# Two-block kernel, one core: the first batch's norm, modulation and first attention put ahead of the bias tables, which are turned beside its experts

## The chip, the core and the metric

One NeuronCore of a Trainium2 chip runs the whole program. The metric is the time of the device in microseconds (us), here as the median of three runs. The engines are TensorE (PE in the profile; PEld is its weight loading), VectorE (DVE), ScalarE (ACT), GpSimd (POOL) and SyncE (SP, whose queue issues the DMA transfers). Each engine runs its own program in order, and the programs meet at semaphores.

## The reference, cut to what matters

The input x is 8 batches of 512 tokens with 128 features. Two blocks are applied; each has a modulation (six vectors per batch from a small product), an attention, and a feed-forward part.

```python
x = L0_attn_x                                             # (8, 512, 128)
mod = (_silu(L0_c) @ L0_wmod).reshape(8, 6, 1, -1)
sa, ca, ga, sb, cb, gb = (mod[:, i] for i in range(6))
ga = (2 * (ga >= 0) - 1) * jnp.maximum(jnp.abs(ga), 0.25)  # gb likewise
h = _layernorm(x, axis=-1) * (1 + ca) + sa
x = x + ga * _L0_attn_ref(h)          # causal, 16 heads of 8, q = k = v = h
h = _layernorm(x, axis=-1) * (1 + cb) + sb
x = x + gb * _L0_ffn_ref(h, ...)      # 32 routed experts (8 chosen), one shared
mod = (_silu(L1_c) @ L1_wmod).reshape(8, 6, 1, -1)        # ga, gb limited as above
h = _layernorm(x, axis=-1) * (1 + ca) + sa
x = x + ga * _L1_attn_ref(h, ...)     # causal, 16 heads of 8, projections, a bias by distance
h = _layernorm(x, axis=-1) * (1 + cb) + sb
x = x + gb * _L1_ffn_ref(h, ...)      # six layers of windowed attention and a gated feed-forward
```

The bias by distance of the second block's attention is `rel_pos_table[clip(i - j + 255)]`, one value per head and distance. Only that attention uses it.

## The kernel before

The program has three parts, one after the other: `blocks` (both modulations, the first attention, the experts and the second attention), `local_layers` (the six layers) and `last_sum`. The change touches `blocks` alone. Five functions there hold the programs of the engines: `sync_program`, `tensor_program`, `scalar_program`, `vector_program` and `gpsimd_program`. Nothing schedules them; the order of an engine is the order in which the code is written, and a wait stands wherever a semaphore is waited for.

For batch 0 the stages run one after another with nothing beside them: the first attention (`attention(0, 0, None)`), then `beside_second(0, u)` (outputs, second norm, routing), then `experts(0)`. From there on the stages of two batches are interleaved: `attention(1, 0, 0)`, `attention(0, 1, 1)`, `experts(1)` and so on. The first attention has 64 units (16 heads in 8 pairs, 4 query tiles each). For a unit PE makes scores, DVE adds the causal table and takes the maximum (`maxima`), ACT takes the exponential, PE transposes the probabilities, and DVE or ACT copies them to one of six tiles `PT` (`copy_probabilities`, three units later). `experts(b)` is a loop over 16 pairs of experts and the shared one, 17 steps `e`; each has one spreading product (`weight`), two products of 512 columns (`up`) and one (`down`) on PE, one activation on ACT and two multiplications on DVE.

What comes ahead of the first attention of batch 0, in the kernel before:

- `sync_program` issues the first x and 25 small loads. All engines wait for all 25 (`s_c`, line 286 of PE and likewise on the others).
- DVE and ACT form the silu (lines 641 to 649), PE makes the modulations twice, in columns (line 284) and in rows (line 287). DVE keeps the columns in `MODT` (lines 652, 655), copies the rows (658) and limits the gates (664 to 671). The rows lie in the `PT` tiles.
- SP stores the rows and the bias row `EB`, waits for both, and loads the bias tables back with shifted addresses into `PT` 0 to 3, 1 MB each (line 250); then come the loads of the gates (254).
- PE multiplies each head's table by a flipped identity (`FLIP`, line 296) into two PSUM banks in turn, and DVE copies it to `BIAS1` (line 937), 16 times. `BIAS1` is read first in `attention(0, 1, 1)`.
- DVE takes the statistics of batch 0 (lines 675, 680), POOL the deviation (974, 976), DVE the norm (685), PE transposes it (302), ACT applies the modulation (542), POOL masks it per pair of heads (970), and the scores start (319).

## Time and profile before

| | us |
|---|---|
| median of three runs | 5291.13 (5290.58 to 5292.35) |
| time of the profiled execution | 5289.32 |
| its span | 5287.3 |
| first scores of batch 0, from the span's start | 84.39 |
| last values of that attention end | 151.6 |
| last product of batch 0's experts ends | 228.8 |

All times in the rows are counted from the span's start. A row of the timeline gives the start, the duration and, in brackets, how long the engine had been idle before it and who ended that. The whole program is in one chain, so the question for a stage is which engine sets its length.

### The profile page before, as it was taken

The page shows a single profiled execution, that of the slowest core. Times are in us where ns is not written, and L with a number is a line of the kernel's source. Part 1 is how long each engine was busy: PE and PEld are TensorE (multiplying, and loading weights), DVE is VectorE, ACT ScalarE, POOL GpSimd, SP SyncE. Part 2 cuts the span into 40 slices and gives each one's busy share as a digit, 9 for nine tenths or more (in the row PEclk, how much of TensorE's full clock was granted, in tenths as well). Part 3 has the DMA queues.
Part 4 walks back from the last instruction along what each step waited for, and adds up shares of the span by engine and source line. Part 5 has one row for each costly group of instructions (what it writes and reads, how often), then busy time and mean ns, then how long its engine had stood idle before and what let it go on. Part 6 is the DMA issues. An engine that isn't in the chain of part 4 may idle for free. (4 is left out here: it accounts for less than half of the span.)

```text
span 5287.3 us, 175307 instructions
## 1 busy us (share of the span) xinstructions
PE 4880.4 (92%) x73203; PEld 3045.5 (58%) x73398; DVE 4016.9 (76%) x7817; ACT 3243.0 (61%) x4650; POOL 1948.2 (37%) x1177
## 2 busy tenths in 40 slices
PE   5899999999999699999999999999999999999996
PEld 2344444444444366666666666666666666666664
DVE  3566665665665588888888888888888888888887
ACT  2365564565464466666666666666666666666664
POOL 0001001101000355555545554555555454555543
PEclk8999999999999899999999999999999999999998
DMA  2000000000000221212212221221211221121113
GB/s 89 3 3 10 7 3 7 9 3 7 8 3 5 75 51 46 50 45 69 48 46 48 66 50 46 48 68 46 50 46 46 68 48 46 46 71 46 46 47 89
DMA packets 227361, 212.51 MB, mean 40 GB/s; under 512 B 78235, under 2 KB 195758, under 8 KB 225310
## 3 DMA queue, kind: packets, MB, share of 16 engines
q1 hardware_dynamic: 226590, 201.36, 15.1%
q8 instruction: 590, 9.67, 0.8%
q14 instruction: 181, 1.48, 0.1%
HBM read 66.93 MB, written 18.94 MB: 16 GB/s over the span
## 5 line engine op out<-in xcount | busy, mean ns | idle before, releaser
L1806 POOL TENSOR_TENSOR l_ROT<-l_ROT,l_T 128x1024 f32<-128x1024 f32 x392 | 920.1, 2363 | 1337.4 <-DVE l_T L1629 1337.4
L1812 POOL TENSOR_TENSOR l_ROT<-l_ROT,l_RN 128x1024 f32<-128x1024 f32 x390 | 733.8, 1902 | 298.7 <-ACT l_RN L1544 290.1
L589 ACT ACTIVATE b_PR<-b_SPO,b_NB 128x128 f32<-128x128 f32 (+3 forms) x1024 | 549.1, 560 | 304.3 <-DVE b_NB L896 301.2
L896 DVE CUSTOM_DVE_ANT_0 b_SPO<-banks,b_BIAS 128x128 f32<-128x128 f32 (+3 forms) x1024 | 481.8, 486 | 323.9 <-PE banks L319 323.4
L1495 ACT ACT_TABLE_LOAD x438 | 562.0, 1283 | 12.6 <-issue 4.8
L1620 DVE TENSOR_TENSOR l_ROT<-banks,l_ROPE 128x1024 f32<-128x1024 f32 x392 | 470.6, 1200 | 127.1 <-ACT l_SQ L1505 126.0
L1629 DVE TENSOR_TENSOR l_T<-banks,l_ROPE 128x512 f32<-128x512 f32 x784 | 500.2, 680 | 0.0
L329 PEld LDWEIGHTS banks<-w_ident,b_PR 128*128 128x128 f32 x2560 | 282.7, 142 | 361.3 <-ACT b_PR L589 205.5
L1635 DVE TENSOR_REDUCE l_SS<-l_SQ 128x16 f32<-128x1024 f32 x392 | 473.5, 1208 | 0.0
L329 PE MATMUL banks<-w_ident,b_PR 128*128 128x128 f32 x2560 | 451.3, 292 | 22.4 <-ACT b_PR L589 15.4
L1505 ACT ACTIVATE l_SQ<-banks 128x1024 f32<-128x1024 f32 x392 | 398.2, 1016 | 92.0 <-PE banks L1278 89.5
L1375 PE MATMUL banks<-l_WO,l_OT 128*128 128x128 f32 x3088 | 381.4, 277 | 56.9 <-ACT l_OT L1537 56.9
L1375 PEld LDWEIGHTS banks<-l_WO,l_OT 128*128 128x128 f32 x3088 | 359.9, 192 | 68.6 <-ACT l_OT L1537 68.6
L1511 ACT ACTIVATE l_VA<-banks 128x1024 f32<-128x1024 f32 x196 | 200.6, 1024 | 321.8 <-PE banks L1294 321.8
L1286 PE MATMUL banks<-l_WQKV,l_XS 128*128 128x512 f32 x784 | 379.8, 607 | 15.7 <-DVE l_PR L1651 15.1
L1278 PE MATMUL banks<-l_WQKV,l_XS 128*128 128x512 f32 x784 | 383.7, 612 | 7.2 <-issue 4.9
L1294 PE MATMUL banks<-l_WQKV,l_XS 128*64 128x512 f32 x1568 | 384.1, 605 | 5.5 <-issue 1.9
L1360 PE MATMUL banks<-l_VA,l_PT 64*32 64x64 f32 x12416 | 339.8, 225 | 19.0 <-issue 19.0
L1331 PEld LDWEIGHTS banks<-l_KT,l_QT 64*32 64x32 f32 x24960 | 273.4, 105 | 143.2 <-issue 140.8
L1360 PE MATMUL banks<-l_VB,l_PT 64*32 64x64 f32 x12416 | 334.1, 224 | 10.7 <-issue 10.7
L1331 PE MATMUL banks<-l_KT,l_QT 64*32 64x64 f32 x24960 | 319.2, 225 | 11.4 <-issue 11.1
L1647 DVE TENSOR_REDUCE l_MX<-banks 128x16 f32<-128x1024 f32 x195 | 237.9, 1220 | 111.9 <-PE banks L1331 110.4
(198 smaller groups left out, 9344.1 us busy)
## 6 DMA issues: line engine op xcount, KB each, us to landing
l_VB<-l_VA SPq DMA_DIRECT2D x784, 128.0 KB, 2.3
l_XA<-scratch_x_work SPq DMA_DIRECT2D x51, 256.0 KB, 3.0
l_XR<-scratch_x_work SPq DMA_DIRECT2D x49, 256.0 KB, 3.4
scratch_x_work<-l_XO SPq DMA_DIRECT2D x48, 256.0 KB, 2.3
l_WQKV<-in_Wqkv SPq DMA_DIRECT2D x7, 1536.0 KB
l_XL<-l_XRES SPq DMA_DIRECT2D x193, 32.0 KB
l_XL<-l_XRES SPq DMA_DIRECT2D x193, 31.8 KB
b_PT<-scratch_ebrow SPq DMA_DIRECT2D x4, 1024.0 KB, 9.5
```

Source lines behind the costliest of these rows:

```text
L329: last = pe.transpose(TP[u % 3][:, 128 * kt:128 * kt + 128], PR[u % NS][:, 128 * kt:128 * kt + 128], ident)
L589: act.activation(PR[u % NS][:, 0:n], SP_[u % NS][:, 0:n], ACT.Exp, bias=NBI[u % NS][:], scale=-1.0)\
L896: ve.tensor_tensor_reduce(out=SP_[u % NS][:, 0:n], in0=SC[u % NS][:, 0:n], in1=bias, scale=-1.0, scalar=3e38, op0=ALU.add, op1=ALU.min, ac ...
L1331: last = pe.matmul(bank(S_AT + r)[32 * w:32 * w + 32, 64 * p:64 * p + 64], QT[rows, p, 32 * w:32 * w + 32], KT[rows, p, 128 * j + 32 * w:1 ...
L1360: last = pe.matmul(bank(O_AT + r)[32 * w:32 * w + 32, 64 * p:64 * p + 64], PT[rows, p, 32 * w:32 * w + 32], v, start=True, stop=True)
L1375: last = pe.matmul(bank(O_AT)[:, 0:D], OT[:, p, :], WO[par][:, p, :], start=(p == 0), stop=(p == PAIRS - 1))
L1495: act.activation(WARM[:, n:n + 1], ONE[:], (ACT.Sqrt, ACT.Exp, ACT.Gelu)[n])
L1620: ve.tensor_tensor(ROT[t % 2][:, i, :].rearrange("p (h d) -> p h d", d=LD), two(at).rearrange("p r (h d) -> p (r h) d", d=LD), ROPE[par][: ...
L1629: ve.tensor_tensor(dst[:, :, a, :], src[:, :, 1 - a, :], ROPE[par][:, t % TT, 2 * i + 1, 32 * a:32 * a + 32].unsqueeze(1).broadcast_to([12 ...
L1635: ve.tensor_reduce(SS[:, LH * i:LH * i + LH], SQ[:, i, :].rearrange("p (h d) -> p h d", d=LD), AX.X, ALU.add)\
L1806: pool.tensor_tensor(x, x, T2[:, i, :], ALU.add).then_inc(done("ad"), 1)
L1812: pool.tensor_tensor(x, x, RN[:, LH * i:LH * i + LH].unsqueeze(2).broadcast_to([128, LH, LD]), ALU.mult).then_inc(done("nr"), 1)
```

## The change

It reorders what comes ahead of the first attention, and moves the turning of the bias tables into batch 0's experts.

- The loads are split over three semaphores: `s_c0` (modulation weights and conditions, 4 loads, issued first), `s_c1` (what the first attention reads, 5 loads) and `s_c` (the other 16, waited for after the first attention).
- DVE takes the statistics of batch 0 first, then the silu, the modulation columns, the norm, the modulation rows, and starts the attention. The bias row is made at unit 14 of that attention and the gate rows at unit 16. POOL's deviation precedes its wait for the loads.
- SP stores the bias row and the rows during the attention, loads the gates, and loads the bias tables after the last values of the attention. The rows lie in `PT` 4 and 5, so the copies of heads 4 and 5 wait for both stores, as does ACT's first copy into `OG`, where the bias row lies.
- PE turns one head at each step `e` from 1 to 16 of `experts(0)`, through one bank (`P[1]`), and DVE copies it at the end of the same step. `FLIP` lies in `X[1]` now.
- Two semaphores of the deviation are merged into one.

The diff, cut to its core:

```diff
-        for dst, src in small:
-            sp.dma_start(dst, src).then_inc(s_c, 16)
+        for dst, src in modulation:
+            sp.dma_start(dst, src).then_inc(s_c0, 16)
+        for dst, src in first:
+            sp.dma_start(dst, src).then_inc(s_c1, 16)
+        for dst, src in small:
+            sp.dma_start(dst, src).then_inc(s_c, 16)
+        sp.wait_ge(s_eb, 2)
+        sp.dma_start(dr["ebrow"], EB).then_inc(s_mw, 16)
         sp.wait_ge(s_ms, 8)
         sp.dma_start(dr["rows"].rearrange("r b d -> b r d"), MR).then_inc(s_mw, 16)
-        sp.wait_ge(s_eb, 3)
-        sp.dma_start(dr["ebrow"], EB).then_inc(s_mw, 16)
         sp.wait_ge(s_mw, 32)
...
+        gates(0)
+        sp.wait_ge(s_gl, 32)
+        gates(1)
+        wait(sp, "a0_pv", 0, NG)
         e = dr["ebrow"]
         for i in range(NG):
...
             sp.dma_start(PT[i][:], src).then_inc(s_bl, 16)
...
+        if b == 0 and a == "a0_" and h in (4, 5) and qt in (0, TT // 2):
+            eng.wait_ge(s_mw, 32)
...
     def tensor_program(pe):
-        pe.wait_ge(s_c, 16 * (NC - 2))
+        pe.wait_ge(s_c0, 16 * NC0)
...
-        pe.wait_ge(s_bl, 16 * NG)
-        for h in range(GH):
-            if h >= 2:
-                pe.wait_ge(s_bf, h - 1)
-            pe.matmul(P[6 + h % 2], FLIP, PT[h // HPG][:, h % HPG, :], start=True, stop=True).then_inc(s_bt, 1)
+        def flip(h):
+            if h == 0:
+                pe.wait_ge(s_bl, 16 * NG)
+            else:
+                pe.wait_ge(s_bf, h)
+            pe.matmul(P[1], FLIP, PT[h // HPG][:, h % HPG, :], start=True, stop=True).then_inc(s_bt, 1)
...
                 beside_experts(b - 1, b + 1, e)
+                if b == 0 and e:
+                    flip(e - 1)
             follow()
             down(b, EP)
+            if b == 0:
+                pe.wait_ge(s_bf, GH)
...
+        pe.wait_ge(s_ms, 1)
         turn(0, "a0_", XN0, P[0])
+        pe.wait_ge(s_ms, 4)
+        pe.wait_ge(s_c1, 16 * NC1)
         attention(0, 0, None, False, None, nothing)
+        pe.wait_ge(s_c, 16 * NC)
...
+        def keep_bias(h):
+            ve.wait_ge(s_bt, h + 1)
+            ve.tensor_copy(BIAS1[:, h, :], P[1]).then_inc(s_bf, 1)
...
+                    if b == 0 and u == 14:
+                        bias_rows()
+                    elif b == 0 and u == 16:
+                        gate_rows()
...
                 if n < nbatch:
                     next_head(n, e)
-
-        for h in range(GH):
-            ve.wait_ge(s_bt, h + 1)
-            ve.tensor_copy(BIAS1[:, h, :], P[6 + h % 2]).then_inc(s_bf, 1)
-        ve.wait_ge(s_bf, GH)
-        for e in range(EP):
+                if b == 0 and e:
+                    keep_bias(e - 1)
+
+        for e in range(7):
             next_head(0, e)
+        silu()
+        modulation_columns()
+        next_head(0, 9)
+        modulation_rows()
+        ve.wait_ge(s_c1, 16 * NC1)
         attention(0, 0, None)
+        ve.wait_ge(s_c, 16 * NC)
```

Three places show what stands where. A row is one group of instructions: its number on the engine, the line, the operation and its tiles.

DVE at its start, before: modulation rows, gates, the 16 copies of the turned tables, then statistics and norm.

```order
7 L655 TENSOR_SCALAR b_MODT<-b_MODT 128x2x8 x2
8 L658 COPY b_PT<-banks 8x384 x4
9 L664 TENSOR_SCALAR b_PT<-b_PT 8x512
10 L665 SCALAR_TENSOR_TENSOR b_PT<-b_PT 8x512
11 L667 TENSOR_SCALAR b_PT<-b_PT 8x512
12 L668 TENSOR_SCALAR b_PT<-b_PT 8x128
13 L669 COPY b_PT<-b_PT 8x128
14 L671 SCALAR_TENSOR_TENSOR b_PT<-b_PT 8x512
15 L937 COPY b_BIAS<-banks 128x512 x16
16 L675 BN_STATS b_ST<-b_XNEXT 128x6 x4
17 L680 BN_AGGR b_MV<-b_ST 128x2 x4
18 L685 TENSOR_SCALAR b_WM<-b_XNEXT,b_MV,b_RD 128x128 x4
```

DVE at its start with the change.

```order
1 L703 BN_STATS b_ST<-b_XNEXT 128x6 x4
2 L708 BN_AGGR b_MV<-b_ST 128x2 x4
3 L660 TENSOR_SCALAR b_CE<-b_CE 128x16
4 L662 RECIPROCAL b_CE<-b_CE 128x16
5 L664 TENSOR_TENSOR b_SIL<-b_CE,b_CT 128x16
6 L668 COPY b_MODT<-banks 128x96
7 L671 TENSOR_SCALAR b_MODT<-b_MODT 128x2x8 x2
8 L713 TENSOR_SCALAR b_WM<-b_XNEXT,b_MV,b_RD 128x128 x4
9 L676 COPY b_PT<-banks 8x384 x4
10 L924 ISA b_SPO,b_NB<-banks,b_BIAS 128x128
```

The statistics come first, the norm follows the modulation columns at once, and gates and bias copies are gone from here.

DVE in the first attention with the change, from the last maxima of head 3 to those of the first units of head 4 (the function `maxima` is one custom instruction and a read of its accumulator).

```order
56 L924 ISA b_SPO,b_NB<-banks,b_BIAS 128x128
57 L924 ISA b_NB 128x1
58 L688 TENSOR_SCALAR b_PT<-b_PT 8x512
59 L689 SCALAR_TENSOR_TENSOR b_PT<-b_PT 8x512
60 L691 TENSOR_SCALAR b_PT<-b_PT 8x512
61 L692 TENSOR_SCALAR b_PT<-b_PT 8x128
62 L693 COPY b_PT<-b_PT 8x128
63 L695 SCALAR_TENSOR_TENSOR b_PT<-b_PT 8x512
64 L924 ISA b_SPO,b_NB<-banks,b_BIAS 128x128
65 L924 ISA b_NB 128x1
```

Before, the same two maxima stand next to each other.

```order
63 L896 ISA b_SPO,b_NB<-banks,b_BIAS 128x128
64 L896 ISA b_NB 128x1
65 L896 ISA b_SPO,b_NB<-banks,b_BIAS 128x128
66 L896 ISA b_NB 128x1
67 L896 ISA b_SPO,b_NB<-banks,b_BIAS 128x256
```

Six instructions of the gate rows now stand between the maxima of units 16 and 17.

PE in `experts(0)`, steps 1 and 2, before (485 is `weight`, 468 and 471 `up`, 491 `down`).

```order
107 L485 MATMUL banks<-b_PT,b_SELC 128x512 x2
108 L468 MATMUL banks<-b_HT,b_WG 128x512
109 L471 MATMUL banks<-b_HT,b_WU 128x512
110 L491 MATMUL banks<-b_PT,b_WD 128x512
111 L485 MATMUL banks<-b_PT,b_SELC 128x512
112 L468 MATMUL banks<-b_HT,b_WG 128x512
113 L471 MATMUL banks<-b_HT,b_WU 128x512
114 L491 MATMUL banks<-b_PT,b_WD 128x512
```

PE at the same place with the change.

```order
106 L493 MATMUL banks<-b_PT,b_SELC 128x512 x2
107 L476 MATMUL banks<-b_HT,b_WG 128x512
108 L479 MATMUL banks<-b_HT,b_WU 128x512
109 L499 MATMUL banks<-b_PT,b_WD 128x512
110 L304 MATMUL banks<-b_PT,b_X 128x512
111 L493 MATMUL banks<-b_PT,b_SELC 128x512
112 L476 MATMUL banks<-b_HT,b_WG 128x512
113 L479 MATMUL banks<-b_HT,b_WU 128x512
114 L499 MATMUL banks<-b_PT,b_WD 128x512
115 L304 MATMUL banks<-b_PT,b_X 128x512
```

One turn of a head's table (line 304) closes each step.

## Rows read from the trace of the kernel before

**Rows 1.** The page: span, and the busy time of each engine over it.

```profile
span 5287.3 us, 175307 instructions
PE 4880.4 (92%) x73203; PEld 3045.5 (58%) x73398; DVE 4016.9 (76%) x7817; ACT 3243.0 (61%) x4650; POOL 1948.2 (37%) x1177
```

**Rows 2.** Timeline, start to first scores: start, duration, engine, line, operation, [idle before <- releaser].

```profile
2.74 0.43 SPq L240 DMA_DIRECT2D b_CT<-in_c1T  x1
...
26.95 0.22 ACT L537 ACTIVATE b_CE<-b_CT 128x16 f32<-128x16 f32 x1 [24.93 <-DMA b_SELC<-in_selc]
...
28.04 2.70 PE L284 MATMUL banks<-b_SIL,b_WM 128*128 128x8 f32 x12 [28.04 <-DVE b_SIL L649]
...
38.75 0.26 DVE L652 COPY b_MODT<-banks 128x96 f32<-128x96 f32 x1 [10.86 <-PE banks L287]
39.04 0.25 DVE L655 TENSOR_SCALAR b_MODT<-b_MODT 128x16 f32<-128x16 f32 x2
39.20 1.93 DVE L658 COPY b_PT<-banks 8x384 f32<-8x384 f32 x4
41.17 0.41 DVE L664 TENSOR_SCALAR b_PT<-b_PT 8x512 f32<-8x512 f32 x1
...
43.53 0.35 SPq L242 DMA_DIRECT2D scratch_rows<-b_PT  x1
...
45.66 2.19 SPq L250 DMA_DIRECT2D b_PT<-scratch_ebrow  x4
...
60.07 16.80 PE L296 MATMUL banks<-b_PT,b_TMP 128*128 128x512 f32 x32 [21.35 <-DMA b_PT<-scratch_ebrow]
...
77.63 0.87 DVE L675 BATCH_NORM_STATS2 b_ST<-b_XNEXT 128x6 f32<-128x128 f32 x4
...
80.38 1.12 DVE L685 TENSOR_SCALAR b_WM<-b_XNEXT,b_MV,b_RD 128x128 f32<-128x128 f32 x4 [1.60 <-POOL b_RD L976]
...
84.39 1.66 PE L319 MATMUL banks<-b_HT,b_QM 64*128 64x128 f32 x8 [1.73 <-POOL b_QM L970]
```

**Rows 3.** DMA issues of the first 40 us: size, us from issue to landing.

```profile
b_SELC<-in_selc SPq DMA_DIRECT2D x1, 384.0 KB, 12.4
...
b_XNEXT<-in_x SPq DMA_DIRECT2D x1, 256.0 KB, 2.8
...
b_CT<-in_c1T SPq DMA_DIRECT2D x1, 4.0 KB, 3.4
```

**Rows 4.** Timeline: one step of batch 0's experts, PE and DVE, and the last values.

```profile
149.26 2.36 PE L342 MATMUL banks<-b_PT,b_VP 128*32 128x512 f32 x32 [0.74 <-issue]
...
191.44 1.02 PE L491 MATMUL banks<-b_PT,b_WD 128*128 128x512 f32 x2
...
192.30 0.38 PE L485 MATMUL banks<-b_PT,b_SELC 96*128 96x512 bf16 x1
...
192.60 0.69 DVE L924 TENSOR_TENSOR b_PT<-banks,b_PT 128x512 f32<-128x512 f32 x1 [1.38 <-PE banks L491]
```

**Rows 5.** Stretches: length, busy us of PE, PEld, DVE, ACT, POOL, granted clock, DMA.

```profile
78.00:84.00 6.00, 1.11 (x4) 0.71 (x4) 1.90 (x11) 0.78 (x1) 1.62 (x3) 0.68 0.00 0
...
84.39:90.05 5.66, 5.66 (x17) 2.44 (x17) 2.33 (x11) 1.60 (x4) 0.62 (x1) 0.50 0.00 1
90.05:149.20 59.15, 57.17 (x377) 28.62 (x376) 37.93 (x154) 45.59 (x95) 4.16 (x6) 1.00 0.01 1
...
183.90:227.20 43.30, 43.29 (x111) 19.30 (x111) 23.32 (x43) 9.74 (x16) 2.63 (x4) 1.00 0.00 1
```

**Rows 6.** Timeline of DVE in the first attention, around units 16 to 19.

```profile
102.02 0.28 DVE L896 CUSTOM_DVE_ANT_0 b_SPO<-banks,b_BIAS 128x128 f32<-128x128 f32 x1
...
103.10 0.42 DVE L896 CUSTOM_DVE_ANT_0 b_SPO<-banks,b_BIAS 128x256 f32<-128x256 f32 x1 [0.79 <-PE banks L319]
...
103.80 0.28 DVE L215 COPY b_PT<-banks 128x128 f32<-128x128 f32 x1
```

**Rows 7.** PE's groups by form within 90.05 to 149.20: count, busy us, mean ns.

```profile
L329 PE MATMUL banks<-w_ident,b_PR 128*128 128x128 f32 x159 | 27.6, 289 | 1.3 <-ACT b_PR L589 0.9
```

More of the change, by code:

```diff
@@ L238, in sync_program @@
+        assert (len(modulation), len(first), len(small)) == (NC0, NC1, NC)
         sp.dma_start(XNEXT[:], xin[0]).then_inc(s_x, 16)
+        for dst, src in modulation:
+            sp.dma_start(dst, src).then_inc(s_c0, 16)
+        for dst, src in first:
+            sp.dma_start(dst, src).then_inc(s_c1, 16)
         for dst, src in small:
             sp.dma_start(dst, src).then_inc(s_c, 16)
+        sp.wait_ge(s_eb, 2)
+        sp.dma_start(dr["ebrow"], EB).then_inc(s_mw, 16)
         sp.wait_ge(s_ms, 8)
@@ L259, in sync_program @@
         gates(1)
+        wait(sp, "a0_pv", 0, NG)
+        e = dr["ebrow"]
+        for i in range(NG):
+            src = bass.AP(e.tensor, e.offset + HPG * i * 640, [[1, 128], [640, HPG], [1, SEQ]])
+            sp.dma_start(PT[i][:], src).then_inc(s_bl, 16)
         wait(sp, "a0_x", 0, 1)
@@ L650, in vector_program @@
-        ve.wait_ge(s_mm, 1)
-        ve.tensor_copy(MODT[:].rearrange("p l k b -> p (l k b)"), P[0][:, 0:12 * NB]).then_inc(s_ms, 1)
-        ve.wait_ge(s_ms, 1)
-        for k in (1, 4):
-            ve.tensor_scalar(MODT[:, :, k, :], MODT[:, :, k, :], 1.0, None, ALU.add).then_inc(s_ms, 1)
-        for i in range(2):
-            for k in range(2):
-                last = ve.tensor_copy(MROW[:, i, 384 * k:384 * k + 384], P[1 + 2 * i + k][0:NB, 0:384])
-        last.then_inc(s_ms, 1)
-        ve.wait_ge(s_ms, 4)
@@ L669, in vector_program, with silu @@
-        ve.tensor_copy(MR[:, 5, :], MROW[:, 1, 3 * D:4 * D])
-        ve.wait_ge(s_ms, 7)
-        ve.scalar_tensor_tensor(mr, ms, -1.0, ma, ALU.add, ALU.mult).then_inc(s_ms, 1)
+        def silu():
+            ve.wait_ge(s_ce, 1)
+            ve.tensor_scalar(CE[:], CE[:], 1.0, None, ALU.add).then_inc(s_ce, 1)
+            ve.wait_ge(s_ce, 2)
+            ve.reciprocal(CE[:], CE[:]).then_inc(s_ce, 1)
+            ve.wait_ge(s_ce, 3)
+            ve.tensor_tensor(SIL[:], CE[:], CT[:], ALU.mult).then_inc(s_ce, 1)
@@ new lines, in modulation_columns, with modulation_rows @@
+        def modulation_columns():
+            ve.wait_ge(s_mm, 1)
+            ve.tensor_copy(MODT[:].rearrange("p l k b -> p (l k b)"), P[0][:, 0:12 * NB]).then_inc(s_ms, 1)
+            ve.wait_ge(s_ms, 1)
+            for k in (1, 4):
+                ve.tensor_scalar(MODT[:, :, k, :], MODT[:, :, k, :], 1.0, None, ALU.add).then_inc(s_ms, 1)
+        def modulation_rows():
+            for i in range(2):
+                for k in range(2):
+                    last = ve.tensor_copy(MROW[:, i, 384 * k:384 * k + 384], P[1 + 2 * i + k][0:NB, 0:384])
+            last.then_inc(s_ms, 1)
@@ L682, in normal @@
         def normal(b, a, x, tiles, mv=MV, rd=RD, xn=XN):
-            wait(ve, a + "rd", b, 1)
+            wait(ve, a + "rd", b, 2)
             for t in tiles:
@@ L973, in deviation @@
             wait(pool, a + "mv", b, TT)
-            pool.tensor_scalar(sd[:], mv[:, :, 1], EPS, None, ALU.add).then_inc(done(a + "sd"), 1)
-            wait(pool, a + "sd", b, 1)
+            pool.tensor_scalar(sd[:], mv[:, :, 1], EPS, None, ALU.add).then_inc(done(a + "rd"), 1)
+            wait(pool, a + "rd", b, 1)
             pool.tensor_tensor(rd[:], sd[:], MHALF[:], ALU.pow).then_inc(done(a + "rd"), 1)
```

88 lines of the change are left out of this document (44 added, 44 removed).

## The prediction

> **What bounds the kernel now.** The page comes first [rows 1]: PE is busy 92% of the span, but that is an average over stages, and the change touches only the first 230 us and the order in them. So the view that decides is the timeline of the beginning [rows 2], read for one thing: what each engine waits for until the first scores start at 84.39 us. Until then nothing runs beside anything. All engines wait for all 25 loads, whose last one ends ACT's wait at 26.95. Silu, modulations and their columns take until 39.29 (39.04 + 0.25). From there to 80.38, where the norm of batch 0 starts, the work is rows, gates, two stores, the loads of the bias tables (issued at 45.66, PE's wait for them ends at 60.07), 16 turns and 16 copies, and then the statistics. None of that is read by the first attention except the statistics and the norm itself. The stretches [rows 5] tell what bounds the two stages that receive the moved work: in batch 0's experts PE is busy 43.29 of 43.30 us, so work added on PE there costs its full length; in the first attention from 90.05 on it is 57.17 of 59.15, in a loop PE-DVE-ACT-PE. Both stages run alone for batch 0, and the rest of the program starts when they end, so a gain ahead of them reaches the end undiminished.
>
> **The change part by part.**
>
> *The first wait.* The engines now wait for four loads. They are issued in the same places as before, and the last of them, the second condition, was issued at 2.74 and landed 3.4 us later [rows 2, 3], at 6.14. The old wait ended with a load that took 12.4 us to land [rows 3], at 26.95. Gain 26.95 - 6.14 = 20.8 us. What the attention reads is issued directly behind, in front of the large expert weights, and has until the scores to land.
>
> *From there to the modulation columns* nothing changes: 26.95 to 39.29, or 12.3 us, so 6.14 becomes 18.5.
>
> *Between columns and norm.* Statistics (0.87 us at 77.63 [rows 2]), their combination and POOL's deviation now stand ahead of the silu and need only x, the first load, issued before the 2.74 of the condition and 2.8 us in landing [rows 2, 3]; they run while PE makes the modulations. The norm can start at 18.5 instead of 80.38. Gone from the path are 80.38 - 39.29 = 41.1 us. The modulation rows, 1.93 us [rows 2], now follow the norm on DVE; PE may not start the scores before them, but they end some 3.1 us after the columns (1.12 + 1.93) and the scores need 4.01 us from the norm's start (84.39 - 80.38 [rows 2]) for transposes, modulation and masks. So they are hidden, with 0.9 us to spare.
>
> First scores then at 84.39 - 20.8 - 41.1 = 22.5 us; **gain 61.9 us**.
>
> *The clock there.* In the old beginning the granted clock fell to 0.50, the lower of the two levels (1.2 GHz), in the pause after the turns, and the first 5.66 us of the attention ran at 0.50 [rows 5]. The new attention starts after a pause of PE behind the modulations too, with four transposes in it. If the clock is still up, half of 5.66 us is won, 2.8; I take none, since the old start had a similar pause, and keep 2.8 as the end of the range.
>
> *The turns in the experts.* A turn is two matmuls of 512 columns, like a `down`, which takes 192.30 - 191.44 = 0.86 us of PE's sequence [rows 4]. 16 of them are 13.8 us, on an engine without idle time there. DVE gets 16 copies of the size of its multiplications, 0.69 us [rows 4]; two multiplications and 1.38 us of idle time fill a step of about 2.8 us, so a step of 3.66 has room for a third operation. The wait that they add: the copy of step e stands ahead of DVE's next multiplications, and waits for the turn at the end of PE's step. After the turn DVE needs three operations, 2.1 us, and the spreading product that needs the last of them is a whole PE step later. So the bound is PE, **+13.8 us**. Below: the first turn may lie partly in PE's last idle gaps, -1. Above: the old loop took 16.8 us for its 16 turns with two banks, 1.05 each [rows 2], +3. The last copy may hold the next attention's first maxima, 0 to 0.7, hidden by ACT's work there. The tables' loads now start after the last values (149.26 + 2.36 = 151.6 in old time) and take about 14.4 us (45.66 to 60.07 [rows 2]); the first turn comes behind 183.90, where the experts' dense stretch begins [rows 5], 32 us after the last values, and if that cover were gone the price would be at most 14.4.
>
> *Bias row and gates in the attention.* At unit 16 DVE gets the gate rows: from 41.17 to the store's issue at 43.53, 2.4 us [rows 2]. Three units later its copy for head 4 waits for the stores. SP's next step in the old order began 2.13 us after the store's issue (45.66 - 43.53), which bounds the landing. In the old trace the maxima of the first units of head 4 end at 102.3 and the copy starts at 103.80 [rows 6]; with 2.4 + 2.1 behind 102.3 it starts at 106.8, 3.0 us late. Queued behind it are the next maxima, and PE waits for the copied tile and for the exponentials. The bias row adds about 0.4 (small operations, none over 0.41 [rows 2]). Upper end 3.4, all passed on; lower end 0, if DVE's idle time of 0.79 us per pair of units [rows 6] and PE's backlog take it up. Since the loop has no slack on PE I stay near the upper end less one such gap: **+2.6 us**. SP's other moved transfers (gates, next x) are queued behind these stores and the tables, and are read 30 us or more later.
>
> *Sum:* -61.9 + 13.8 + 2.6 = **-45.5 us**. The profiled execution, 5289.32 us with a span of 5287.3, becomes 5243.8; the median of the runs is 1.8 above the profiled one, so 5291.13 - 45.5 = 5245.6. This is 0.86%, four times what a measurement of this kernel can tell from no change (about 0.2%, 10.6 us).
>
> **The rivals.**
>
> *The clock stays low in the first attention* (the slower side). Before, PE had 17 us of dense turns just ahead of it. If these were what let the clock rise at 90.05, it would now stay at 0.50 through the attention: PE's 57.17 busy us [rows 5] double, and 5245.6 + 57.2 = 5303. It decides from 45.5 us, four fifths of that stretch. Against it: the clock was back at 0.50 when the attention began, 5.66 us of the attention's own work later it read 1.00, and nothing but that work lay between [rows 5]. About half of PE's busy time there is transposes, 27.6 us [rows 7]. The Trainium skill (TensorE: Matmul & The Clock Gate, Part 4: PE-mode transpose) says that transposes do not count as busy for the clock and do not bring it up; by that rule a start made mostly of transposes would stay slow, which is this rival. The trace does not bear it out for this mixture. 2%.
>
> *The turns cost nothing*, taken up by waits that I do not see: 5245.6 - 13.8 = 5232. Against it 43.29 of 43.30 [rows 5]. 4%.
>
> *The turns lock PE and DVE step by step*: PE would wait in each step for copy and multiplication after the turn, 0.69 us more, 16 times, 11 us: 5257. For it: one bank instead of two. Against it: the order of the waits above. 6%.
>
> *The early wait is not early* (the change doesn't do what it says): the four loads land together with the rest, since all share the same engines; then 20.8 us are not won, 5266. Against it: the landings of rows 3 differ by 9 us. 4%.
>
> **How the numbers follow.** Forecast 5245.6, 82%; rivals 2, 4, 6 and 4%; 2% for something unseen, most of it still faster. The forecast's ends: all gains (clock -2.8, turns -1, attention -2.6, loads -1) give 5238; all costs (turns +3, attention +0.8, last copy +0.7, loads +1) give 5251. This range leaves out the rivals and little else, so it is the range given. Faster by over 0.2% hold the forecast, all rivals but the clock's, and most of the unseen: 97%; within 1%; slower 2%.
>
> **What would show it.** Right: PE's modulations start near 7 us, the first scores near 22.5, the attention is 2 to 3 us longer than before with one long wait on DVE near unit 19, PE in `experts(0)` steps by 3.66 us without idle time, and everything behind lies 45 us earlier. Wrong: an expert step over 3.8 us with PE waiting for DVE's copy; PE waiting for the tables at the first turn; a granted clock of 0.50 past the first 6 us of the attention; or scores that wait for a load.

## The result and the profile after

| | before | after |
|---|---|---|
| time, median (lowest to highest) | 5290.85 us (5282.56 to 5292.35, 4 runs) | 5233.75 us (5228.02 to 5239.65, 4 runs) |
| profiled execution: span | 5287.3 | 5229.0 |
| first scores start | 84.39 | 20.36 |
| first scores to the last values of the first attention | 64.87 | 65.10 |
| last values to batch 0's last `down` | 78.39 | 92.78 |
| last `down` of batch 0 starts | 227.65 | 178.24 |
| the six layers begin (first load of `l_WQKV`) | 1764.23 | 1714.98 |
| first to last store of x in the layers | 3336.03 | 3327.05 |

The median is 57.1 us lower (ratio 0.9894, with its 95% interval [0.9882, 0.9906]), where 45.5 were forecast. Of all executions one, of run 8, fell in a slow state (6141.5 us) and is left out below, so that run's median is 5209.99 us where an expectation further down has 5213.1. The time lies 4 us below the range. The table, of one trace each, tells where the difference is: everything ahead of the layers gives -64.0 + 0.2 + 14.4 = -49.4 us, against the forecast -45.5, and the layers, which the change doesn't touch, give another 9.0.

The page after, beside [rows 1]: PE's busy time is much the same (this trace records 195 products more than that of before; two later ones of the change, with 73203, have 4865.1 and 4873.4), so the time was won where PE waited.

```profile
span 5229.0 us, 175513 instructions
...
PE 4896.2 (94%) x73398; PEld 3040.5 (58%) x73398; DVE 4014.4 (77%) x7817; ACT 3242.6 (62%) x4650; POOL 1948.4 (37%) x1177
```

The timeline of the start after, beside [rows 2] (start, duration, engine, line, operation, [idle before <- releaser]):

```profile
2.74 0.43 SPq L245 DMA_DIRECT2D b_CT<-in_c1T  x1
...
6.48 0.22 ACT L553 ACTIVATE b_CE<-b_CT 128x16 f32<-128x16 f32 x1 [4.47 <-DMA b_CT<-in_c1T]
...
7.55 2.70 PE L293 MATMUL banks<-b_SIL,b_WM 128*128 128x8 f32 x12 [7.55 <-DVE b_SIL L664]
...
12.84 1.87 PE L293 MATMUL banks<-b_SIL,b_WM 128*128 128x8 f32 x12
...
16.58 1.11 DVE L713 TENSOR_SCALAR b_WM<-b_XNEXT,b_MV,b_RD 128x128 f32<-128x128 f32 x4
...
20.36 1.60 PE L327 MATMUL banks<-b_HT,b_QM 64*128 64x128 f32 x8 [1.89 <-POOL b_QM L1005]
```

ACT's wait ends at 6.48 with the second condition, whose load is issued at 2.74 as before. The norm follows the modulations at 16.58, and the scores start at 20.36. One thing here was not forecast: the second dozen of modulations takes 1.87 us where the first takes 2.70. In [rows 2] the first dozen took 2.70 too, and in that trace the second took as long:

```profile
33.32 2.73 PE L284 MATMUL banks<-b_SIL,b_WM 128*128 128x8 f32 x12
```

The stretches after, beside [rows 5] (length, busy us of PE, PEld, DVE, ACT, POOL, then the granted clock, DMA share, GB/s): the cold start of the attention, the rest of it, the restart of PE behind batch 0's routing, and the experts.

```profile
20.36:24.02 3.66, 3.66 (x12) 1.61 (x12) 1.29 (x8) 1.60 (x4) 0.52 (x1) 0.53 0.95 343
24.02:85.40 61.38, 58.47 (x382) 29.03 (x381) 41.34 (x164) 45.92 (x95) 4.16 (x6) 1.00 0.06 16
115.24:119.00 3.76, 3.76 (x8) 1.73 (x9) 0.55 (x1) 1.19 (x2) 0.00 (x0) 0.50 0.00 0
122.50:178.10 55.60, 55.60 (x143) 24.53 (x141) 31.28 (x57) 9.13 (x15) 2.63 (x4) 1.00 0.00 0
```

The first attention runs at 1.00 from 24.02 on; only 3.66 us of it, in place of 5.66, are mostly at the lower level of 0.50. In the experts PE is busy without a gap, as in [rows 5], though they now hold the turns.

One step of batch 0's experts after, PE and DVE, beside [rows 4] (L499 is `down`, L304 the turn, L493 `weight`; L699 is DVE's copy of the turned table):

```profile
122.51 1.02 PE L499 MATMUL banks<-b_PT,b_WD 128*128 128x512 f32 x2
...
123.37 1.02 PE L304 MATMUL banks<-b_PT,b_X 128*128 128x512 f32 x2
...
124.23 0.38 PE L493 MATMUL banks<-b_PT,b_SELC 96*128 96x512 bf16 x1
...
124.43 0.69 DVE L699 COPY b_BIAS<-banks 128x512 f32<-128x512 f32 x1 [2.60 <-PE banks L304]
...
125.03 0.68 DVE L956 TENSOR_TENSOR b_PT<-banks,b_PT 128x512 f32<-128x512 f32 x1
...
125.75 0.69 DVE L961 TENSOR_TENSOR b_PT<-banks,b_PT 128x512 f32<-128x512 f32 x1
126.16 1.02 PE L499 MATMUL banks<-b_PT,b_WD 128*128 128x512 f32 x2
```

From `down` to `down` it is 126.16 - 122.51 = 3.65 us, and the copy stands first in DVE's row of three and ends well before PE needs the third.

DVE and SP in the first attention after, beside [rows 6] (L688 to L695 are the gate rows, L221 the copy of the next masked probabilities):

```profile
37.28 0.41 DVE L688 TENSOR_SCALAR b_PT<-b_PT 8x512 f32<-8x512 f32 x1
...
39.54 0.27 DVE L924 CUSTOM_DVE_ANT_0 b_SPO<-banks,b_BIAS 128x128 f32<-128x128 f32 x1
39.64 0.35 SPq L253 DMA_DIRECT2D scratch_rows<-b_PT  x1
...
...
41.42 0.29 DVE L221 COPY b_PT<-banks 128x128 f32<-128x128 f32 x1 [0.91 <-DMA scratch_rows<-b_PT]
```

The gate rows take DVE 39.54 - 37.28 = 2.3 us. The wait behind them is 0.91 us, ended by the store of the rows.

### The profile page after: what moved, and what is told of

It is laid out like the page before. It is cut to its first block and busy times, and to the rows that moved or that the text cites. A ratio compares the mean times of both kernels' runs of the same rounds, so it can differ in the third digit from the quotient of the medians.

```text
span 5229.0 us, 175513 instructions
## 1 busy us (share of the span) xinstructions
PE 4896.2 (94%) x73398; PEld 3040.5 (58%) x73398; DVE 4014.4 (77%) x7817; ACT 3242.6 (62%) x4650; POOL 1948.4 (37%) x1177
## 3 DMA queue, kind: packets, MB, share of 16 engines
q8 instruction: 590, 9.67, 0.8%
## 5 line engine op out<-in xcount | busy, mean ns | idle before, releaser
L337 PE MATMUL banks<-w_ident,b_PR 128*128 128x128 f32 x2560 | 450.8, 291 | 22.4 <-ACT b_PR L607 15.4
```

Of the source, the lines that this page charges most:

```text
L337: last = pe.transpose(TP[u % 3][:, 128 * kt:128 * kt + 128], PR[u % NS][:, 128 * kt:128 * kt + 128], ident)
```

## The experiments

There are two questions: are the terms of the sum what they were said to be, and where do the further 9 us in the layers come from? Runs 1 to 4 and 9 to 12 were on one chip, 5 to 8 on a second and 13 to 16 on a third; each is compared with the kernel before on its own chip, whose medians were 5284.8 (39 runs, the repetition below among them), 5292.8 (11) and 5287.3 (7).

### How much a repetition moves

> The kernel before, unchanged, as a control of what repeats. Theory A (the change is worth the 49.3 us that the trace shows ahead of the six layers, and the other 6 to 9 us of the difference are scatter of the six layers between executions): the ratio to the kernel before is 1.000 within 0.2%, single times spread over 8 us or more, and the stretch from the first store of a layer's x to the last one, 3336.0 us in the first trace, comes out differently by several us with the same code. Theory B (the layers really run faster behind the changed beginning): that stretch comes out at 3336 within 1 us again.

The kernel before, unaltered: 5283.5 us (5280.03 to 5287.56), ratio 0.9995 [0.9986, 1.0004], and 3335.2 us in the layers. Its beginning moved too: first scores at 85.29, last `down` of batch 0 at 229.89 and the layers at 1766.58.

> The changed kernel, unchanged. Theory A: over more runs the difference to the kernel before shrinks from 57 us toward 49 us (ratio 0.9907), and the stretch of the six layers, 3327.05 us in its first trace, is not the same again. Theory B: ratio stays at 0.989 and the stretch stays near 3327. Both: first scores at 20.4 us, last values at 85.5, last product of the first experts at 178.2.

The change, unaltered: 5232.01 us (5225.88 to 5240.92), ratio 0.9905 [0.9890, 0.9920]. On this chip the five executions of the change have a median of 5232.9, 51.9 below the 39 of before. So the gain is 52 to 57 us, and one kernel's executions lie up to 15 us apart. The layers took 3326.0 us again and began at 1714.59. The three runs that the forecast took as its base spread over 1.8 us and gave no idea of that.

> The changed kernel unaltered, a third time. In its two profiles so far the six layers took 3327.05 and 3326.00 us from the first to the last store of x, although the other kernels, whose layers have the same code, ran from 3325 to 3342. Theory A (the layers vary from one execution to the next, whatever the kernel): anywhere from 3325 to 3342, and it may differ from 3326.5 by several us. Theory B (the stretch belongs to the program): 3326.5 within 1.5. The part ahead of the layers should take 1712.5 to 1717.5 us by both: 49 us less than before, with the first scores at 20.3 if the rate of PE rises within the modulations, and at 22.6 if it doesn't.

5235.56 us, with 3328.5 us in the layers, which begin at 1720.46, 3 us later than the 1712.5 to 1717.5 expected. A third trace of the change, PE at the start:

```profile
7.44 2.70 PE L293 MATMUL banks<-b_SIL,b_WM 128*128 128x8 f32 x12 [7.44 <-DVE b_SIL L664]
...
12.72 2.73 PE L293 MATMUL banks<-b_SIL,b_WM 128*128 128x8 f32 x12
...
22.84 1.65 PE L327 MATMUL banks<-b_HT,b_QM 64*128 64x128 f32 x8 [1.90 <-POOL b_QM L1005]
```

Here both dozens of modulations keep the lower rate, and the scores start at 22.84, which is the forecast's 22.5. Of the three traces of the change two show the faster second dozen (scores at 20.36 and 20.20), one doesn't; of four others with the same beginning (runs 4, 5, 7, 12) one does. So these 2.3 us are decided anew in each execution. Over the pairs of traces of both kernels the layers begin 44 to 52 us earlier. The Trainium skill (TensorE: Matmul & The Clock Gate, Part 1) says that how much of a kernel's beginning runs at the low rate differs from run to run; these traces agree.

### The early wait by itself

```diff
     def scalar_program(act):
         act.wait_ge(s_c0, 16 * NC0)
+        act.wait_ge(s_c1, 16 * NC1)
+        act.wait_ge(s_c, 16 * NC)
```

> The change with the split of the loads undone: ACT's first exponential waits for all 25 loads again, everything else as in the change. Forecast's step: the loads all land near 27 us, so first scores come 20.5 us later than in the change, at 40.9, and the time is 20.5 us longer than the change. If the rise of the granted clock within the modulations (12.8 us) hangs on the time since the start rather than on PE's own work, the modulations here run at one speed from the first to the last; if they do not, they take the 10.7 us of the kernel before, and 2 us are lost on top (22.5 us).

5253.77 us (5250.23 to 5256.58), ratio 0.9941 [0.9927, 0.9954], 21.8 us above run 2. Its timeline:

```profile
24.72 1.28 ACT L555 ACT_TABLE_LOAD   x1 [24.72 <-DMA b_BO<-in_bO]
...
27.08 2.70 PE L293 MATMUL banks<-b_SIL,b_WM 128*128 128x8 f32 x12 [27.08 <-DVE b_SIL L666]
...
32.37 2.73 PE L293 MATMUL banks<-b_SIL,b_WM 128*128 128x8 f32 x12
...
42.02 1.22 PE L327 MATMUL banks<-b_HT,b_QM 64*128 64x128 f32 x6 [1.89 <-POOL b_QM L1007]
```

The modulations start at 27.08, 19.5 us later than with the change, and stay at the lower rate throughout (2.73 in the second dozen); the scores start at 42.02, 21.8 after those of run 2. So the early wait is worth 19.5 to 20.5 us, the rest of the 21.8 is the rate. In its trace the two stages behind the scores took 3.4 us more than in run 2, so that the layers began 25.1 us later than there.

### The turns

Two kernels leave the turns and their copies out (so the biases of the attentions that read the tables are not the reference's). In the first the tables are set to zero on POOL:

```diff
-                if b == 0 and e:
-                    flip(e - 1)
...
-                if b == 0 and e:
-                    keep_bias(e - 1)
...
+        pool.memset(BIAS1[:], 0.0).then_inc(s_bf, 1)
```

> The change without the turns: the 16 turns and their copies are left out and the bias tables are zeros set by POOL, so the output differs. Forecast's step (PE is the bound of the experts): the steps fall from 3.66 to 2.80 us and the time by 13.8 to 14.4 us. Rival (the turns are hidden under other waits): no difference. Rival (PE and DVE are locked step by step): 20 us or more.

5229.53 us, ratio 0.9898 [0.9883, 0.9913], only 2.5 below run 2. From the weights' transposes to the last `down` it takes 48.4 us where the change takes 63.0, so 14.6 are gone. But the way there was 6.4 us longer, and the layers took 3339.6 us, 12.5 more than in the first trace of the change. For the longer way the timeline shows why, in this kernel

```profile
99.88 6.93 POOL L1024 MEMSET b_BIAS<- 128x8192 f32 x1
99.96 7.50 DVE L711 TENSOR_SCALAR b_XN<-b_X,b_MV,b_RD 128x128 f32<-128x128 f32 x4 [1.48 <-POOL b_RD L1009]
```

and the same norm in the change:

```profile
99.18 1.11 DVE L713 TENSOR_SCALAR b_XN<-b_X,b_MV,b_RD 128x128 f32<-128x128 f32 x4 [1.48 <-POOL b_RD L1011]
```

DVE's norm starts 0.08 us after POOL's memset and ends 0.65 after it, seven times as long as otherwise, and it is on the path to the logits. The experiment had put a new cost in place of the one it took away. So a second one loads the tables into their place as they are:

```diff
-            sp.dma_start(PT[i][:], src).then_inc(s_bl, 16)
+            sp.dma_start(BIAS1[:, HPG * i:HPG * i + HPG, :], src).then_inc(s_bl, 16)
```

> The change without the turns, and without the large memset on POOL that stood on the path in r4: the tables are loaded, unturned, straight into the tile that the second attention reads, so the output differs. If PE bounds the experts, the last product of batch 0's experts ends 14.4 us earlier than in the change, at about 163.4 to 164, steps of 2.80 instead of 3.66 us, and nothing else ahead of the layers moves. Theory A (scatter of the layers): the layers' stretch lies anywhere between 3326 and 3340 us. Theory B (the layers' length belongs to the program's text): it need not be that of the change, and the total differs from the change by something else than 14.

5228.11 us, ratio 0.9879 [0.9864, 0.9893]. PE in its experts (`weight` of two steps):

```profile
131.35 0.38 PE L493 MATMUL banks<-b_PT,b_SELC 96*128 96x512 bf16 x1
...
134.14 0.38 PE L493 MATMUL banks<-b_PT,b_SELC 96*128 96x512 bf16 x1
```

A step is 134.14 - 131.35 = 2.79 us, 0.86 less than the 3.65 with a turn, 16 times 13.8. The last `down` started at 169.49 all the same, and not at 163.4 to 164: the scores came at 22.70, and from 118.54 to 127.56 the granted clock was at 0.50.

> The change without the turns, the bias tables loaded unturned (so the computation is not the reference's in the first attention biases), unaltered, a second time. First profile: 3340.99 us in the layers, scores at 22.7, layers start at 1706.17. Theory A: the layers anywhere from 3325 to 3342. Theory B: 3341.0 within 1.5.

5220.17 us. From the weights' transposes to the last `down` it took 49.0 us here, with a granted clock of 0.50 until 121.53 only, and 51.0 in run 5, against 62.9 to 63.1 in the three traces of the change: the turns cost 12 to 14 us. The old loop without them took 48.8 in the first trace of before and 51.0 in the second. The layers took 3333.4 us and not 3341.

### PE kept busy at the start

18 products of 128 columns on the identity while the first loads are under way, 6 ahead of the first norm's transposes and 6 behind them:

```diff
+        idle(18)
         pe.wait_ge(s_c0, 16 * NC0)
...
+        idle(6)
         pe.wait_ge(s_ms, 1)
         turn(0, "a0_", XN0, P[0])
+        idle(6)
```

> The change with work that nobody reads on PE: 18 products of the identity while the first loads land, 6 before and 6 behind the transposes of the first norm. If the granted clock follows PE's own work, the modulations run at the upper level from their start, 5.4 us instead of 8.6, and the first unit of the attention too, another 1 to 2 us: first scores at 17 to 17.5 instead of 20.4, last values at 81 to 82 instead of 85.5. If the clock rose at 12.8 us for a reason of its own, nothing moves, or the added products delay the modulations by up to 2 us.

PE at its start, and the stretch of its first attention:

```profile
5.83 2.17 PE L291 MATMUL banks<-w_ident 128*128 128x128 f32 x18
7.84 1.40 PE L298 MATMUL banks<-b_SIL,b_WM 128*128 128x8 f32 x12
...
17.72 0.93 PE L332 MATMUL banks<-b_HT,b_QM 64*128 64x128 f32 x8 [0.56 <-POOL b_QM L1012]
```

```profile
17.72:81.10 63.38, 60.49 (x392) 29.97 (x392) 42.55 (x172) 47.43 (x99) 4.71 (x7) 1.00 0.16 46
```

All modulations now run at the higher rate (1.40 us for a dozen), the scores start at 17.72, the attention has no stretch at 0.50 and its last values start at 81.20, 4.3 us earlier than with the change. Yet the time was 5242.08 (5238.23 to 5248.06), ratio 0.9911 [0.9896, 0.9925]. The trace says where the gain went: the layers took 3341.78 us, 15 more than with the change.

> The change with the products on PE during the first loads, unaltered, a second time. Its first profile had 3341.78 us in the layers, 15 us more than the change. Theory A: anywhere from 3325 to 3342, 3334 as the middle. Theory B: 3341.8 within 1.5, and the layers start at 1711 again.

On another chip, 5240.23 us, and the layers took 3340.47, from 1711.79 on. The 15 us came back.

### Turns in the routing pause

Six turns are put behind batch 0's first `up`, where PE waits for the routing, with ACT copying them (`GAP = 6`); ten stay in the experts:

```diff
             up(b, 0)
+            if b == 0:
+                for h in range(GAP):
+                    flip(h)
             turn_weights(b)
...
-                if b == 0 and e:
-                    flip(e - 1)
+                if b == 0 and e and GAP + e - 1 < GH:
+                    flip(GAP + e - 1)
```

> The change with 6 of the 16 turns moved to where PE waits 7.4 us for DVE's routing (108 to 115 us), into two banks, and their copies on ACT, which is idle there. Forecast's step (a turn in the experts costs its PE time): the experts have 6 turns less, 5.2 us, and the products behind the gap run at the upper clock level, 1 to 2 us more: last product of the experts 6 to 7 us earlier, at 171 to 172. Rival: the turns in the gap delay the routing's product, and the gain is below 4 us.

5231.15 us (5227.20 to 5236.02), ratio 0.9889 [0.9875, 0.9903]. PE's row of the turns, and the stretch behind the pause:

```profile
110.00 6.19 PE L308 MATMUL banks<-b_PT,b_X 128*128 128x512 f32 x12
117.62 0.42 PE L488 MATMUL banks<-w_identb,b_CB 128*96 128x128 bf16 x4 [1.43 <-DVE b_CB L859]
```

```profile
117.62:121.00 3.38, 2.52 (x10) 1.10 (x11) 1.40 (x3) 1.19 (x2) 0.00 (x0) 1.00 0.00 0
```

Last values to last `down` takes 85.4 us in place of 92.8. Six turns are 6 x 0.86 = 5.2 of the 7.4; the other 2.2 agree with the clock, which is at 1.00 behind the turns, where the change has 0.50 from 115.24 to 119.00. The last `down` starts at 173.22 and not at 171 to 172, since the scores came at 22.89 here.

> The products that keep PE busy (also 20 of them in the pause before the second norm's transposes) and 8 turns in the gap together. Sum of the parts: 4 us from the start, 6.9 us from 8 turns, 3 us from products at the upper level between 100 and 120 us: last product of the experts at about 164 instead of 178.2, and 14 us less in all than the change, if the layers take the same time.

The two edits together, with eight turns in the pause and 20 products ahead of the second norm's transposes, took 5209.99 us (5207.53 to 5220.49), ratio 0.9853 [0.9840, 0.9866]. The last `down` starts at 164.75, where 164 was expected, and the layers begin at 1700.07, 14.9 us earlier than in the first trace of the change, and take 3325.35.

> The change with PE kept busy and eight turns in the routing pause, unaltered, beside before on this chip. On the other chip it took 5213.1 against 5292.8, ratio 0.9853 [0.9840, 0.9866]; here 0.985 to 0.988 is expected, 5208 to 5222 against 5285. Its layers took 3325.35; by the theory of the text (P) 3325.4 within 2 and the same pattern of bodies (correlation 0.5 or more with its first trace), by theory A anything from 3325 to 3342 and a correlation about 0.

On a third chip 5212.07 (5210.42 to 5214.18), ratio 0.9862 [0.9845, 0.9878]. Its layers took 3324.8 us, and their pattern (see below) has a correlation of 0.80 with the first trace, both as expected by the theory of the text. This version is 75 to 83 us below the kernel before on the two chips. The change itself was not run on them; the ratios, 0.985 and 0.986 against 0.989 and 0.991, have intervals that don't overlap, so it is below the change as well.

### The layers

In these traces the same code of the layers took 3325 to 3342 us. The code is a loop (`with eng.Fori(0, nlayers // 2) as lp:`) of three passes over two layers of eight batches, so there are 48 stores of x and 47 intervals between them, and the same instructions are executed again 16 intervals later. Either the layers vary from one execution to the next (theory A), or the stretch belongs to the program (theory B). The repetitions speak for the program: before 3336.0 and 3335.2, the change 3327.1, 3326.0 and 3328.5, with busy PE 3341.8 and 3340.5. But run 12 took 3333.4 where run 5, the same text, took 3341.0, so chance has a share.

> The kernel before, with 18 products of 128 columns on PE ahead of its first wait, where PE has 27 us without work, so the order of the work is that of before and only PE's program is moved by 18 instructions. Nothing ahead of the layers depends on them: the modulations start at 27 to 28 us, the layers at 1764 to 1767; if the products bring the clock up, the modulations take 8 us in place of 10.7 and all behind lies 2.7 earlier. Theory A: the layers' stretch is drawn anew, 3325 to 3342, and the time is that of before, ratio 1.000 within 0.001. Theory B: the stretch takes a new value and keeps it, and the ratio may be off by up to 0.002 to either side (10 us).

```diff
     def tensor_program(pe):
+        for _ in range(18):
+            pe.matmul(P[7][:, 0:128], ident, ident, start=True, stop=True)
         pe.wait_ge(s_c, 16 * (NC - 2))
```

5280.97 us (5276.8 to 5287.44), ratio 0.9990 [0.9981, 1.0000]. The products end 20.9 us ahead of the modulations and change nothing there. The sum over the layers moved by 2 us only (3333.67), but where the time is spent moved. The first rows are PE in the layers of this kernel, at the product with the values, in the 2nd, 18th and 34th interval:

```profile
2021.35 0.24 PE L1362 MATMUL banks<-l_VB,l_PT 64*32 64x64 f32 x1 [1.27 <-issue]
...
3157.67 0.24 PE L1362 MATMUL banks<-l_VB,l_PT 64*32 64x64 f32 x1 [1.27 <-issue]
...
4294.29 0.24 PE L1362 MATMUL banks<-l_VB,l_PT 64*32 64x64 f32 x1 [1.27 <-issue]
```

1.27 us of idle time, released by nothing that the profile shows, at the same instruction in each pass. Neither trace of the kernel before has a gap over 0.5 us without a releaser in these intervals: the lengths are 69.9, 69.9 and 69.9 us in it, 71.9, 73.0 and 72.2 here. So the gaps are at fixed instructions, and moving PE's program by 18 products moves them. With busy PE the 8th interval is 75.8 us long in one trace and 75.2 in the other, 71.4 before. The gaps in it, in run 6

```profile
2367.49 0.99 PE L1321 MATMUL banks<-l_WQKV,l_XS 128*128 128x512 f32 x1 [2.26 <-issue]
...
2396.34 0.30 PE L1403 MATMUL banks<-l_VA,l_PT 64*32 64x64 f32 x2 [1.46 <-issue]
```

and in run 10, on another chip:

```profile
2371.75 0.70 PE L1321 MATMUL banks<-l_WQKV,l_XS 128*128 128x512 f32 x1 [2.26 <-issue]
...
2400.29 0.30 PE L1403 MATMUL banks<-l_VA,l_PT 64*32 64x64 f32 x2 [1.16 <-issue]
```

What is at a fixed place? The page of the kernel before has this row on the queue that brings the program (packets, MB, share):

```profile
q8 instruction: 590, 9.67, 0.8%
```

That is 9.67 MB / 590 = 16.4 KB a packet. All instruction bytes over all instructions, (9.67 + 1.48) MB / 175,307, are 64 bytes each, so a packet is 256 instructions. The 18 products had added 72 instructions, 4 each. This gives a test: moving PE's program by one or two whole pieces should bring the old pattern back, half a piece should not.

> The kernel before with 32 products ahead of PE's first wait instead of 18. The instruction counts of the traces grew by 72 for 18 products, so 4 each: 128 instructions of PE are put ahead of all else. Theory P (the program's instructions reach PE in pieces of 16.4 KB, which is 9.67 MB over 590 packets of the instruction queue; at 64 bytes each, 11.15 MB over 175,307 instructions, a piece is 256 instructions; PE pauses where a piece ends at a place without slack): the ends of the pieces are moved by half a piece, so the pattern of long and short bodies of the layers is another than that of before, and the correlation of its deviations with the two traces of before is about 0 or below. Theory A (the layers vary by chance): the correlation is as low as for any pair. Layers' stretch 3325 to 3342 by both.

> The kernel before with 64 products ahead of PE's first wait: 256 instructions, one whole piece. Theory P: the ends of the pieces fall on the same instructions of the layers as in the kernel before, so the pattern of the bodies is that of before (correlation with its traces near the 0.71 that these two have with each other) and the stretch is 3335.6 within 2. Theory A: correlation about 0. A third (the text matters, but by something else than pieces of 256): about 0, with a stretch that differs from 3335.6.

> The kernel before with 128 products ahead of PE's first wait: 512 instructions, two whole pieces, some 15 us of PE in a wait of 27. Theory P: the pattern of before again, correlation near 0.7, stretch 3335.6 within 2. Theory A: correlation about 0. The third: about 0.

The three kernels, one execution each, differ from run 11 in one number, 32, 64 or 128 products for 18. The 128 took 31.0 us and not 15, and held the modulations back until 32.75, though the layers still began at 1765.98. The pages bear the size of a piece out: the row above has 590 packets, and with 64 and 128 products it reads

```profile
q8 instruction: 591, 9.68, 0.8%
...
q8 instruction: 592, 9.70, 0.8%
```

With 18 and with 32 products it is 593; why three more is not shown. For each trace, the deviations of its 47 intervals from the mean over the 18 traces were correlated with those of the two traces of before:

```
kernel                  instructions   correlation with      first to last
                        put ahead      before   before again store, us
before                       0           -        0.69       3336.03
before again                 0          0.69       -         3335.22
18 products (run 11)        72         -0.19     -0.05       3333.67
32 products (run 13)       128         -0.43     -0.38       3336.79
64 products (run 14)       256          0.66      0.86       3332.66
128 products (run 15)      512          0.75      0.53       3334.89
```

Half a piece destroys the pattern, one and two pieces bring it back, as far as two traces of the same text agree. (The three passes repeat each other, so a correlation rests on 16 different intervals rather than 47.) The stretch of run 14 missed its 3335.6 within 2 by 0.9 us. Run 13 looks instead like the kernel with busy PE (0.83 and 0.87 with its two traces), whose 30 products are 120 instructions; its 8th interval takes 75.7 us and has gaps at the places of run 6's, 15.4 and 44.4 us behind its start (15.7 and 44.5 there):

```profile
2421.44 0.30 PE L1333 MATMUL banks<-l_KT,l_QT 64*32 64x64 f32 x3 [1.81 <-issue]
...
2450.45 0.21 PE L1362 MATMUL banks<-l_VA,l_PT 64*32 64x64 f32 x1 [1.21 <-issue]
```

So the layers' pattern of pauses belongs to the place of PE's program within pieces of 256 instructions, and not to chance. That PE there waits for its next instructions is the likeliest reading; the trace shows only that nothing else releases it. The layers' stretch differs between texts by up to 17 us; from one execution to another of the same text mostly by 0.5 to 2.5, once by 7.6. The pattern alone does not fix the sum: run 13 has that of run 6 and takes 5 us less.

## Why the prediction was right, and where it was wrong

**What bounds the kernel** held as far as the layers: the last `down` of batch 0 starts 49.4 us earlier, the layers 49.25. From the one to the other it took 1536.6 and 1536.7 us in the two traces of before, 1536.7, 1536.8 and 1539.1 in the three of the change.

**The first wait**, forecast 20.8: 26.95 - 6.48 = 20.5, and 19.5 to 20.5 by run 3. Right, and the rival of an early wait that isn't early is out: its four loads did not land with the rest.

**Between columns and norm**: the norm starts behind the columns, the 41.1 us are gone, DVE's modulation rows are hidden. Right. The scores came at 22.84 in one trace of the change and at 20.2 to 20.4 in two; the step "I take none" on the clock is the term mis-sized there, by 2.3 us in some executions, and it had looked at the wrong place for it: the rise comes within the modulations and not in the attention.

**The clock in the attention**: the rival of a low clock is out. Of PE's 58.5 busy us from 24.02 on, 28.0 are transposes,

```profile
L337 PE MATMUL banks<-w_ident,b_PR 128*128 128x128 f32 x160 | 28.0, 289 | 1.3 <-ACT b_PR L607 0.9
```

and the granted clock of that stretch is 1.00. But the rival's premise, a start made mostly of transposes, was not met: up to 24.02 the attention's PE work has one transpose, of 0.33 us, beside scores and values (in the 5.66 us of [rows 5] it has two). So the rise is no test of the rule of the Trainium skill that the prediction weighed (TensorE: Matmul & The Clock Gate, Part 4: PE-mode transpose). What the trace shows is that the clock stays at 1.00 through 61.4 us in which transposes are about half of PE's work. The cold start was 2 us shorter than before, which gives 1.0 back.

**Bias row and gates**, forecast +2.6: the whole attention grew by 0.2, and by 1.2 without the shorter cold start. POOL's masks show it: from the fourth, ahead of the gate rows, to the fifth, behind them, it takes 9.08 us in all three traces of the change and 7.86 in both of before. The delay of the copy was sized right: it starts 21.06 us behind the first scores (41.42 - 20.36) in place of 19.41 (103.80 - 84.39), which is 2.6 late with the 1.0 of the cold start added. Mis-sized is what is passed on. The prediction passed all of it on, but behind that copy DVE has three more idle times in the old trace, of 0.56, 0.37 and 1.43 us up to 108.11, and with the change only 1.10 us of them, ahead of 44.31, is left: 1.4 of the 2.6 are taken up.

**The turns**, forecast +13.8: the step is 3.65 us as forecast, from the weights' transposes to the last `down` it is 63.0 us against 48.8 and 51.0, +12 to +14.2, and leaving the turns out gives 12 to 14.6 back (runs 4, 5, 12). Neither the lock step by step nor the free turns happened: PE is busy 55.60 of 55.60 us. The tables, loaded from 87.87 on, were not waited for by the first turn at 123.37.

**The sum** of what the prediction reasoned about is then -49.4 measured against -45.5; 3.9 us of the miss of 11.9, in the clock at the start (2.1) and the gate rows (2.4), with 0.6 the other way in the turns. The larger part of the miss is a step that the prediction didn't have: it took all that follows as fixed, "the rest of the program starts when they end, so a gain ahead of them reaches the end undiminished". The start of the layers moved by what was won, but their own length fell by 6.7 to 10 us, in each of three traces of the change, with the layers' code unaltered. The change alters PE's program ahead of the layers, and with it the place of the pauses: the intervals from the 10th, 26th and 42nd store on, for instance, took 71.0, 71.3 and 71.3 us before and take 69.9, 69.9 and 69.9 now. Before, PE pauses there at one instruction, as long in the second trace as in this first,

```profile
2578.10 0.21 PE L1360 MATMUL banks<-l_VB,l_PT 64*32 64x64 f32 x1 [0.54 <-issue]
...
3713.21 0.21 PE L1360 MATMUL banks<-l_VB,l_PT 64*32 64x64 f32 x1 [0.80 <-issue]
...
4851.82 0.21 PE L1360 MATMUL banks<-l_VB,l_PT 64*32 64x64 f32 x1 [1.07 <-issue]
```

and in no trace of the change. Most pauses stayed where they were: the change's traces have a correlation of 0.31 to 0.62 with those of before, and by the count of the repeated traces, 175318 against 175307, it adds only 11 instructions in all to the engines' programs. Added up over the 47 intervals, PE's idle times over 0.15 us that nothing releases are 64.8 and 65.2 us in the traces of before and 58.8 and 60.8 in the second and third of the change (the first, with its 195 more records, can't be set beside them): 4.0 to 6.4 of the 6.7 to 10. That the positions decide such pauses is shown by runs 13 to 15; that all of the change's 9 us are of this kind isn't, since no kernel had the old beginning at the new positions, and the change moves the programs of the other engines too, which no run moved alone. That part stays open.

**The range** was too narrow for the same reason. It added up the bounds of the terms, and had no share for the executions, though one kernel's times scatter by 10 to 15 us, nor for the base: all 61 executions of before have a median of 5286.7, 4.4 below the one used.

## What to carry to other kernels

Work on the idle stretch ahead of the first dense stage is worth its whole length, and work moved onto a busy PE costs its whole length: both were priced within 3 us from single rows of the trace. The turns belonged in a pause of PE, where they also keep the clock up, and not beside the experts. Where a gain below 0.3% is to be told from none, or a time forecast within 10 us, an edit ahead of a long program needs a share in the range for what lies behind it, some 10 us here, because moving PE's instructions alone moves its pauses.

## What the runs showed of the hardware that was not expected

- PE's pauses in a long program repeat at fixed instructions, of 0.5 to 2.3 us each in the rows shown. Their pattern comes back when the program is moved by 256 or 512 instructions (correlation 0.53 to 0.86, runs 14 and 15), and doesn't with 128 (-0.43 and -0.38, run 13).
- The rate of PE at the start: the second dozen of small products takes 2.73 us in one execution of the change and 1.87, with the rise within it, in another. 18 idle products right ahead bring 1.40 for the first dozen already (run 6); when 20.9 us lie between those products and the first dozen, it takes 2.70 again (run 11).
- DVE's norm of 1.11 us took 7.50 beside POOL's memset of 6.93 (run 4). The Trainium skill (GPSIMD Engine Reference, Specifications) says that the two engines share an interface to SBUF and contend there for some of DVE's forms; the trace shows the contention, with DVE's four operations ending 0.65 us behind POOL's one, and not whether theirs is such a form.
